# One gathered tile in 125 fetched row by row on SyncE's queue, and edge bounds turned by TensorE

## What was changed

For macros 1 to 24 of each layer, GpSimd leaves out the last tile of the fifth item of the macro's first body (c = 0, j = 4, k = 4). SyncE fetches these 128 rows during the macro before, in bodies 1 to 4: after each of the two pairs of stores or loads of a body it loads 16 row numbers into registers, eight at a time, and issues 16 copies of one row each into slot 25, a slot added to `rows`. The other tiles of that item's second group move up by one slot. Consumers of the item wait for these copies too. The loops of SyncE and GpSimd are unrolled so that these bodies are known when the program is built. At the start the bounds are loaded as two rows of 625 on one partition, and 13 one-column products on TensorE lay them out over 125 partitions.

```diff
-        rows = sb("rows", [P, SLOTS, P])
+        rows = sb("rows", [P, SLOTS + 1, P])
+        FAR_ITEM, FAR_ROWS, FAR_GATHERED = BODY - 1, P // (CH - 1), 16
+        slot = lambda c, j, k: G * j + k + (isinstance(c, int) and c == 0 and j == FAR_ITEM and k >= GROUPS[1][0])
...
+            def landed(self, p, m, c, j):
+                if j < BODY - 1:
+                    return 16 * G * (p * NBODY + m * CH + c) + 16 * G
+                return p * 16 * (G * NBODY - M) + m * 16 * (G * CH - 1) + 16 * G * c + 16 * (G - 1)
+
+            def wait_rows(self, eng, p, m, c, j):
+                eng.wait_ge(self.land[j], self.landed(p, m, c, j))
+                if isinstance(c, int) and c == 0 and j == BODY - 1:
+                    eng.wait_ge(self.far_first, 16 * (p + 1))
+                    eng.wait_ge(self.far_in, 16 * P * (p * (M - 1) + m))
+
+            def item_used(self, p, seq):
+                return p * (NIT + 1) + seq + 7 if self.n == 0 else 2 * p * NIT + 2 * seq + 12
...
+            def far_rows(L, m, at):
+                for r in range(at, at + FAR_GATHERED // 2, FAR_GATHERED // 2):
+                    loads, nodes = nc.values_load_multi_w_load_instructions(
+                        raw_ends[G * BODY - 1:G * BODY, 0, r:r + FAR_GATHERED // 2], [mybir.EngineType.SP],
+                        min_val=0, max_val=N - 1)
+                    for i, node in enumerate(nodes):
+                        sp.dma_start(rows[r + i:r + i + 1, SLOTS, :], L.table[ds(node, 1), :]).then_inc(L.far_in, 16)
...
# store_body, after the two transfers of step q
+                    if far is not None:
+                        m, c = far
+                        if (c, q) == (1, 0):
+                            after(sp, sp_turn, L.meta_in, 16 * 3 * (L.preps_before(p) + m + 2))
+                            after(sp, sp_turn, L.used, L.item_used(p, IM * m + FAR_ITEM))
+                        for h in range(2):
+                            far_rows(L, m, FAR_ROWS * (c - 1) + FAR_ROWS // 2 * q + FAR_GATHERED // 2 * h)
...
-                        with sp.Fori(1, CH) as c:
-                            store_body(L, p, m * CH + c)
+                        for c in range(1, CH):
+                            store_body(L, p, m * CH + c, far=(m, c))
...
# GpSimd
-                    with pool.Fori(0, NBODY) as n:
+                    def gather_body(m, c):
+                        n = m * CH + c
+                        static = isinstance(c, int)
...
-                            for s in range(G * j, G * j + G):
+                            for k in range(G):
+                                far = static and j == FAR_ITEM and k == G - 1
+                                if far and not isinstance(m, int):
+                                    continue
                                 pool.indirect_dma_start(
-                                    out=rows[:, s, :], out_offset=None, in_=L.table[:, :],
...
+                                    out=rows[:, slot(c, j, k), :], out_offset=None, in_=L.table[:, :],
...
+                    gather_body(0, 0)
+                    with pool.Fori(1, CH) as c:
+                        gather_body(0, c)
+                    with pool.Fori(1, M) as m:
+                        gather_body(m, 0)
+                        with pool.Fori(1, CH) as c:
+                            gather_body(m, c)
...
# ScalarE's queue at the start: three scattered loads over 125 partitions go
-            act.dma_start(raw_bases, bases[:, :, 0], allow_slow_non_contiguous=True).then_inc(bounds_in, 16)
...
+            act.dma_start(raw_bounds[:, 0, :], bounds[:, :, 0], allow_slow_non_contiguous=True).then_inc(bounds_in, 16)
+            act.dma_start(raw_bounds[:, 1, :], bounds[:, :, G * P - 1],
+                          allow_slow_non_contiguous=True).then_inc(bounds_in, 16)
...
# TensorE at the start
+            for k in range(3):
+                mm(bank[1][0:NBODY, BODY + k:BODY + k + 1], base_f[:, 1 + BODY:1 + BODY + NIT]
+                   .rearrange("p (r i) -> p i r", i=BODY)[:, k, :], ones[0:1, 0:1], start=True, stop=True)
+            for k in range(BODY):
+                mm(bank[1][0:NBODY, k:k + 1], rows_of_five[:, k, :], ones[0:1, 0:1], start=True, stop=True)
+                last = mm(bank[1][0:NBODY, BODY + 3 + k:BODY + 4 + k], last_of_five[:, k, :], ones[0:1, 0:1],
+                          start=True, stop=True)
+            last.then_inc(bounds_turned, 1)
```

More of the change, by code:

```diff
@@ L98, in build_gnn @@
         block_i = sb("block_i", [1, NIT + 1], i32)
-        block_f = sb("block_f", [1, NIT + 1])
         small = sb("small", [P, 4])
@@ L116, in build_gnn @@
         hot = sb("hot", [P, 3, G, W])
+        FAR_ITEM, FAR_ROWS, FAR_GATHERED = BODY - 1, P // (CH - 1), 16
+        slot = lambda c, j, k: G * j + k + (isinstance(c, int) and c == 0 and j == FAR_ITEM and k >= GROUPS[1][0])
         d1 = rows[:, :, :].rearrange("p s d -> p (s d)")[:, 0:C1].bitcast(i32)
         falls = agg[:, 2 * NODES - (C1 - 1):2 * NODES].bitcast(i32)
[L120 to L124, removed]
+        raw_bounds = scratch[0:1, 0:2 * NIT].bitcast(i32).rearrange("p (k i) -> p k i", k=2)
+        last_nodes = scratch[0:1, 1280:1280 + NIT]
+        ends = scratch[0:1, 1920:1922]
+        bounds_f = scratch[0:NBODY, 1984:1984 + 2 * BODY + 3]
+        spans = scratch[0:NBODY, 2000:2000 + 3 * BODY]
+        block_f = scratch[0:1, 1280:1280 + NIT + 1]
         place = [0]
@@ L165, in build_gnn @@
         bounds_in = sem("bounds_in")
-        bounds_zeroed = sem("bounds_zeroed")
+        bounds_f_set = sem("bounds_f_set")
+        bounds_turned = sem("bounds_turned")
         fallen = sem("fallen")
@@ L211, in __init__ @@
                 self.added = s("added")
+                self.far_in = s("far_in")
+                self.far_first = s("far_first")
                 self.walked = s("walked")
@@ L329, in store_out, with store_body @@
                 sp.dma_start(out[ds(at, P), :], fo).then_inc(fin_stored, 16)
-            def store_body(L, p, n, macro=None, prep=None):
+            def far_rows(L, m, at):
[5 more added lines that the diff above has]
+                        sp.dma_start(rows[r + i:r + i + 1, SLOTS, :], L.table[ds(node, 1), :]).then_inc(L.far_in, 16)
+            def store_body(L, p, n, macro=None, prep=None, far=None):
                 steps = STEPS[L.n]
@@ L419, in _ @@
                                   p * (NIT + 1) + seq + 2 if L.n == 0 else 2 * p * NIT + 2 * seq + 2)
-                            for s in range(G * j, G * j + G):
+                            for k in range(G):
+                                far = static and j == FAR_ITEM and k == G - 1
+                                if far and not isinstance(m, int):
+                                    continue
                                 pool.indirect_dma_start(
-                                    out=rows[:, s, :], out_offset=None, in_=L.table[:, :],
-                                    in_offset=bass.IndirectOffsetOnAxis(ap=picks[:, s:s + 1], axis=0),
-                                ).then_inc(L.land[j], 16)
+                                    out=rows[:, slot(c, j, k), :], out_offset=None, in_=L.table[:, :],
+                                    in_offset=bass.IndirectOffsetOnAxis(ap=picks[:, G * j + k:G * j + k + 1], axis=0),
+                                ).then_inc(L.far_first if far else L.land[j], 16)
+                    gather_body(0, 0)
[5 more added lines that the diff above has]
+                            gather_body(m, c)
                     if L.n == 0:
@@ L436, in _ @@
                           allow_slow_non_contiguous=True).then_inc(order_in, 16)
-            edges = dst.rearrange("(r i e) -> r i e", i=BODY, e=G * P)
-            bases = dst.rearrange("(a i e) -> a i e", a=1, e=G * P)
-            act.dma_start(raw_bases, bases[:, :, 0], allow_slow_non_contiguous=True).then_inc(bounds_in, 16)
[L440 to L446, removed]
+            bounds = dst.rearrange("(a i e) -> a i e", a=1, e=G * P)
+            act.dma_start(raw_bounds[:, 0, :], bounds[:, :, 0], allow_slow_non_contiguous=True).then_inc(bounds_in, 16)
+            act.dma_start(raw_bounds[:, 1, :], bounds[:, :, G * P - 1],
+                          allow_slow_non_contiguous=True).then_inc(bounds_in, 16)
             act.dma_start(d1, dst.rearrange("(r c) -> r c", r=P)).then_inc(order_in, 16)
@@ L494, in copy_picks, with scale_rows @@
                      ).then_inc(L.picks_ready, 1)
-            def scale_rows(L, p, n, j, g):
+            def scale_rows(L, p, n, j, g, c):
                 seq = n * BODY + j
@@ L503, in scale_rows @@
                 for k in range(z - a):
-                    row = rows[:, G * j + a + k, :].rearrange("p (c u) -> p c u", u=MUL)
+                    row = rows[:, slot(c, j, a + k), :].rearrange("p (c u) -> p c u", u=MUL)
                     y = lambda c: y_edge[:, c, ds((n % (2 * CH)) * SLOTS + G * j + a + k, 1)]
@@ L584, in walk_body @@
```

(30 more changed lines are left out.)

## What the kernel has to compute

```python
edge_index = jnp.stack([src, dst])
h = jnp.maximum(_layernorm(x, axis=-1), 0.0)
# layer 0
msgs = edge_weight[:, None] * h[src]
x = x + segment_sum(msgs, dst) @ W.T + b
h = jnp.maximum(_layernorm(x, axis=-1), 0.0)
# layer 1: a small network on edge_attr_8 gives weights w0..w3 of each edge
s, v = h[:, :32] @ W_up_s * inv, einsum('nui,uw->nwi', h[:, 32:], W_up_v) * inv
ss, vs = s[src], v[src]
mji = concatenate([ss*y_s*w0, (vs . y_v)/R3*w3, ss*y_v*w1, vs*y_s*w2])
message = segment_sum(mji, dst) / 10.0
x = x + linear(message)
```

## Where the time went without the edit

| What | Before |
|---|---|
| time, median of 3 (range) | 7927.53 us (7927.11 to 7928.55) |
| time of the profiled execution | 7926.46 us |
| its span | 7924.7 us |
| PE (TensorE matmul) busy | 5686.1 us, 72% |
| DVE (VectorE) busy | 3998.6 us, 50% |
| ACT (ScalarE) busy | 3243.0 us, 41% |
| POOL (GpSimd) busy | 5919.1 us, 75% |
| mean granted TensorE clock | 0.973 of full speed |
| chain that ended last | POOL 39%, issue 27%, PE 22% of the span |

### One profiled run, no edit

One profiled execution on the slowest core, in us unless ns is written; L12 is line 12 of the kernel. 1 busy time (PEld: TensorE's weight loads), 2 busy tenths in 40 slices (PEclk: granted clock), 3 DMA queues, 4 the chain that ended last, 5 costly groups with the idle time before them and its releaser, 6 DMA issues.

```text
span 7924.7 us, 163073 instructions
## 1 busy us (share of the span) xinstructions
PE 5686.1 (72%) x29957; PEld 4908.7 (62%) x29957; DVE 3998.6 (50%) x13894; ACT 3243.0 (41%) x10347; POOL 5919.1 (75%) x6265
## 2 busy tenths in 40 slices
PE   3555555555555555555589899889989999998998
PEld 2444444444444444444477777778778777777777
DVE  5333333333333333333356676667666766666676
ACT  2111111111111111111157677767767776777677
POOL 4777777777777777777777777777777777777777
PEclk9999999999999999999999999999999999999999
DMA  4222222222222222222222222222222222222222
GB/s 110 62 63 62 62 62 63 62 62 62 62 62 62 62 62 62 62 63 62 62 67 69 69 67 67 72 66 67 67 71 66 67 69 68 68 66 72 66 67 69
DMA packets 451799, 525.42 MB, mean 66 GB/s; under 512 B 185209, under 2 KB 345235, under 8 KB 451354
## 3 DMA queue, kind: packets, MB, share of 16 engines
q0 software_dynamic: 200656, 410.89, 20.5%
q1 hardware_dynamic: 248144, 110.19, 5.1%
q10 hardware_dynamic: 2682, 1.68, 0.1%
HBM read 466.38 MB, written 55.88 MB: 66 GB/s over the span
## 4 chain that ended last, share of the span: by engine, by line
POOL 39%; issue 27%; PE 22%; ACT 4%; DMA 3%; POOLq 2%; ACTq 2%; DVE 2%; DVEq 0%
POOL rows L421 39%; PE bank L1110 7%; PE bank L1025 4%; PE bank L1008 4%; PE bank L1014 3%; ACT arena L433 2%; DMA rows<-up_table,picks 2%; POOLq L237 1%; PE bank L988 1%; PE bank L1050 1%; PE bank L1000 1%; ACTq L433 1%; ACT scratch L523 1%; ACT arena L514 0%; DMA rows<-h_table,picks 0%
## 5 line engine op out<-in xcount | busy, mean ns | idle before, releaser
L421 POOL DMA_INDIRECT rows<-h_table,picks x3125 | 2952.5, 945 | 1028.0 <-issue 1025.0
L421 POOL DMA_INDIRECT rows<-up_table,picks x3125 | 2948.8, 944 | 963.4 <-issue 923.7
L1098 PE MATMUL bank<-hot,rows 128*128 128x64 f32 x6250 | 1444.2, 419 | 977.1 <-DMA rows<-h_table,picks 977.1
L1098 PEld LDWEIGHTS bank<-hot,rows 128*128 128x128 f32 x6250 | 1389.1, 331 | 1036.2 <-issue 738.0
L433 ACT ACTIVATE arena<-rows,arena 128x128 f32<-128x128 f32 x6250 | 1783.8, 363 | 46.6 <-issue 12.5
L1110 PEld LDWEIGHTS bank<-hot,scratch 128*128 128x128 f32 x12500 | 1644.5, 200 | 249.6 <-DVE scratch L891 113.3
L1110 PE MATMUL bank<-hot,scratch 128*128 128x64 f32 x12500 | 1623.9, 280 | 49.6 <-DVE scratch L891 49.4
L790 DVE TENSOR_TENSOR agg<-bank,agg 128x64 f32 x626 | 140.7, 225 | 1913.8 <-PE bank L1098 1902.4
L433 ACT ACTIVATE picks<-src_t 128x5 int32 (+1 forms) x1255 | 257.0, 205 | 1815.9 <-DMA rows<-h_table,picks 1519.7
L1025 PE MATMUL bank<-a_pair,scratch 128*128 128x256 f32 (+1 forms) x3756 | 997.6, 376 | 0.0
L877 DVE TENSOR_REDUCE arena<-arena 128x64 f32<-128x192 f32 x1250 | 533.5, 427 | 864.5 <-ACT arena L433 855.8
(11 more groups left out here) (122 smaller groups left out, 4080.8 us busy)
## 6 DMA issues: line engine op xcount, KB each, us to landing
rows<-h_table,picks POOLq DMA_INDIRECT x3125
rows<-up_table,picks POOLq DMA_INDIRECT x3125
up_table<-scratch SPq DMA_DIRECT2D x252, 64.0 KB
x_table<-scratch SPq DMA_DIRECT2D x251, 64.0 KB
scratch<-x_table SPq DMA_DIRECT2D x251, 64.0 KB
out_dram<-arena SPq DMA_DIRECT2D x251, 64.0 KB
arena<-in_edge_attr_dram SPq DMA_DIRECT2D x156, 100.0 KB
arena<-in_edge_attr_dram SPq DMA_DIRECT2D x26, 250.0 KB
```

The costliest lines, as they stand in the source:

```text
L421: pool.indirect_dma_start(out=rows[:, s, :], out_offset=None, in_=L.table[:, :], in_offset=bass.IndirectOffsetOnAxis(ap=picks[:, s:s + 1], ...
L1098: last = mm(b_sums[j][:, 0:W], rows[:, G * j + t, :], hot[:, third, t, :], start=t == 0, stop=t == G - 1)
```

## Measured

Change in run time: -0.67%.

The changed kernel took 7873.18 us (median of 4, 7872.16 to 7878.72) against 7927.9 us (median of 4) for the kernel before beside it: 54.7 us less, a ratio of 0.9933 with a 95% interval of 0.992 to 0.9945.

A forecast was written before the change was run, and what follows sets the result against it. The prediction took GpSimd's gather issue, one every 1.25 us, to bound both layers. Savings of 30 us in layer 0, 24 in layer 1 and 5 at the start sum to 59 us: 7927.5 - 59 = 7869 us, range 7856 to 7905.

The forecast's parts named there:

- GpSimd's count as the bound: Both layers: GpSimd sets the pace, starting one gather of 128 rows every 1.25 us, with nothing else waited for.
- Layer 0: GpSimd's gathers in layer 0: 24 fewer at 1.25 us each take 30 us off the path.
- Layer 1: GpSimd's gathers in layer 1: 24 fewer save at most 30 us, counted as 24 us since TensorE is close behind.
- The start: Before the first statistics: two scattered loads of bounds go, one row load and 13 small products come; 5 us saved.
- SyncE's room: SyncE's queue: 32 row copies per body at 0.6 to 0.8 us, 19 to 26 us, fit beside the stores in 31 us.
- The fear that every row would cost the full 1.23 us: SyncE's copies: 32 rows need 39 us, bodies last 43 us rather than 31, time about 10,230 us; slower at all 0.11.

## Afterwards

### Why the prediction was right in sum and wrong in three of its terms

**The main cause.** Each gather that GpSimd doesn't issue saves its whole pace of 1.25 us. With GpSimd's 48 gathers taken away and nothing put in their place, so that these tiles' sums were made from other rows, the kernel took 7870.85 us, 58.9 us less than before; with all gathers back and SyncE's copies kept it took 7935.3 us, 5.5 us more than before, which isn't set apart from no change. In the traces GpSimd's gathers stay 1.25 us apart in both layers, 0.94 us busy and 0.30 us gap, and it waits for other engines less than 50 us in all of layer 1 (38.0 us for VectorE and 10.4 us for ScalarE in the changed kernel), and most of that is the ordinary gap. The step that named GpSimd's count as the bound held. The Trainium skill, page Perfetto Trace Analysis, section DMA Optimizations, says that where generating descriptors is the bottleneck, spreading DMAs over the engines that can issue them may help. The trace agrees: the DMA engines were busy 24% of layer 0 in both kernels, and moving 48 gathers of 6,250 to another issuer gave 54.7 us, the start's loss of 2.0 us included.

**Layer 0, forecast 30 us, measured 27.7 us.** The layer from first to last gather went from 3903.6 to 3875.9 us. The missing 2.3 us are not the copies: without them 1.9 us were still missing. They lie in the gathers themselves: these were busy 2931.9 us rather than 2952.5, 20.6 us less where 24 gathers of 0.945 us are 22.7. Spread over 3,100 gathers it is 0.7 ns each. With the old start put back, and copies and loops as in the changed kernel, the layer was 29.5 us shorter than before, so this may be scatter between executions; what makes it stays open.

**Layer 1, forecast 24 us, measured 27.4 us.** I had held 6 us back because TensorE is close behind there. The reason was wrong: with the gathers taken away and no copies the layer was 30.0 us shorter, so the consumers followed in full. What the layer loses comes with the copies, which the forecast put at nothing. The changed kernel lacks 2.6 us against that run; with the old start put back and the same program in this layer the layer was 21.3 us shorter than before and lacked 8.7; and copies beside all gathers made it 5.7 us longer than before. In these three traces VectorE waits 116, 114 and 83 us of the layer for blocks of `x1_table` that SyncE loads, and no such wait shows in the two kernels without copies. GpSimd's waits for VectorE, above the ordinary gap of 0.30 us, come to about 3, 7 and 5 us, against 0.4 us with the gathers taken away and no copies. So a reserve was due, but for a late SyncE and not for TensorE, and its size differs between these three executions.

**The start, forecast 5 us saved, measured 2.0 us lost.** This step failed in its sign. The forecast set two scattered loads of bounds less against one row of bounds more and 13 products on TensorE; in fact three loads went and one came. The loads were all issued 13.6 us sooner, but the bounds arrived only 4.2 us sooner, at 26.42 us rather than 30.65, and the detour ate more than that: VectorE waited 5.75 us for the 13 products, which TensorE made one after another 0.43 us apart, and the first statistics began 2.1 us late. With the old start put back the first gather came at 88.7 us instead of 90.2.

**SyncE's room, forecast 0.6 to 0.8 us a row and 19 to 26 us a body, measured 0.77 us a row and 24.6 us.** The cost of the rows held. The stores beside them were put at about 4 us a body and took some 6, with the loads of their block numbers and short waits: two steps took 31.03 us in a body of 31.2 us. The conclusion that it fits was right, but with almost nothing to spare, and layer 1 paid a few us for it. Raising the 16 rows after each pair of stores to 20 made the kernel take 8021 us in a single execution, slower than before the change. The fear that every row would cost the full 1.23 us, for a time of 10,230 us, did not come true, since one load fills eight registers in 0.72 us; its direction was right, and with 20 rows the loss is there. That loss is also milder than a sum of full bodies: layer 0 took up 1.1 us for each pair of stores without losing anything, with every fifth body free of copies, and the loss was all in layer 1.

**The sum.** Forecast -30 - 24 - 5 = -59 us and 7869 us; measured -27.7 - 27.4 + 2.0 - 0.1 = -53.2 us of span and 7873.18 us. The range of 7856 to 7905 held it. The errors of the start (7.0 us) and of layer 0 (2.3 us) lie one way and that of layer 1 (3.4 us) the other, so the sum came closer than the start did by luck in part.

### What to carry to other kernels

Where one engine issues DMAs back to back and waits for nobody, its pace times the number of its instructions is the price list, and moving an instruction away is worth the whole pace; check in the waits that the consumers have room. Before rows are moved to another queue, add up what that queue's engine does for one row with register load, range check and address, not the copy alone, and for the transfers that it already issues, and compare it with the period it must fit in: here 16 rows for each pair of stores filled it, and 20 lost more than the change had won. A shorter load that needs a new handover between two engines is only a gain if the handover takes less than the data arrive earlier.

### What the runs showed of the hardware

- A load of eight row numbers into SyncE's registers took 547 to 853 ns, median 718, 90 ns a register. The Trainium skill, page DMA: Bandwidth & Descriptors, section Latency and other measured facts, gives a floor of about 600 ns for a `tensor_load`. The trace agrees nearly: the median lies above it; the shortest, 547 ns, lies a little below, and there the measured number counts.
- A row copy of 512 bytes that repeats the row of the copy before it was issued 0.32 us after that one on SyncE, and the copy of the next row, whose number stood in a register, 0.41 us later; 0.228 us is the DMA instruction. With its share of the load and of the range check a row took 0.77 us.
- With three loads of bounds that scatter over 125 partitions replaced by one row on one partition, the last load was issued 13.6 us sooner, and VectorE had the bounds 4.2 us sooner.
- GpSimd's gather didn't slow down beside a second stream of DMA issues: its median was 944 ns in both layers before and after, with 6,144 row copies from SyncE's queue beside it.
